# Competitive feed-forward of a fused transformer: two norms from one variance, bidders computed beside the bids

**Trace summary.** One profiled execution on the slowest core, in us unless ns is written; L12 is line 12 of the kernel. 1 busy time (PEld: TensorE's weight loads), 2 busy tenths in 40 slices (PEclk: granted clock), 3 DMA queues, 4 the chain that ended last, 5 costly groups with the idle time before them and its releaser, 6 DMA issues.

```text
span 408.0 us, 8933 instructions; the slowest of 8 cores (405.4 to 408.0 us)
## 1 busy us (share of the span) xinstructions
PE 365.8 (90%) x2982; PEld 254.8 (62%) x2982; DVE 174.0 (43%) x478; ACT 171.9 (42%) x392; POOL 32.2 (8%) x96
## 2 busy tenths in 40 slices
PE   1989998989998999998889889999999999888796
PEld 1777755667654476666557677877755476444574
DVE  1232383264366335921153232425266238665322
ACT  1545355363338332532641223216137434876231
POOL 0610100042011010000000000000010020100000
PEclk9999999999999999999999999789999999999999
DMA  7999930000000000000000000000000000000000
GB/s 180 321 288 206 346 132 2 2 2 2 0 2 2 2 0 2 2 2 0 2 1 2 0 2 2 0 2 1 2 1 2 2 2 2 2 2 4 1 2 13
DMA packets 4635, 15.65 MB, mean 38 GB/s; under 512 B 651, under 2 KB 2603, under 8 KB 3952
## 3 DMA queue, kind: packets, MB, share of 16 engines
q1 hardware_dynamic: 4592, 15.08, 13.0%
HBM read 14.95 MB, written 0.13 MB: 37 GB/s over the span
## 4 chain that ended last, share of the span: by engine, by line
PE 70%; DVE 11%; issue 8%; ACT 7%; DMA 1%; DVEq 1%; POOL 0%; ACTq 0%; SPq 0%; POOLq 0%
PE banks L363 12%; PE banks L450 7%; PE banks L744 4%; PE banks L634 4%; PE banks L544 3%; PE banks L375 3%; PE banks L758 2%; PE banks L779 2%; PE banks L368 2%; PE banks L627 2%; PE banks L1037 2%; PE banks L1090 2%; PE banks L1104 2%; DVE maxima L926 2%; DMA constants<-in_consts 1%
## 5 line engine op out<-in xcount | busy, mean ns | idle before, releaser
L363 PE MATMUL banks<-constants 128*128 128x256 bf16 x804 | 103.1, 278 | 0.4 <-ACT arena L1741 0.4
L363 PEld LDWEIGHTS banks<-constants 128*128 128x128 bf16 x804 | 79.3, 100 | 19.0 <-issue 3.3
L868 ACT ACTIVATE arena<-banks 128x512 f32<-128x512 f32 x80 | 44.8, 596 | 25.7 <-PE banks L661 21.9
L926 DVE TENSOR_REDUCE maxima<-banks 128x2 f32<-128x512 f32 x73 | 47.2, 686 | 16.7 <-PE banks L544 11.0
L544 PE MATMUL banks<-key_stacks,query_stacks 64*128 64x256 bf16 x192 | 34.4, 268 | 1.1 <-ACT query_stacks L513 0.8
L634 PE MATMUL banks<-query_stacks,key_stacks 64*128 64x256 bf16 x192 | 30.1, 266 | 4.6 <-ACT maxima_as_rows L853 2.5
L634 PEld LDWEIGHTS banks<-query_stacks,key_stacks 64*128 64x128 bf16 x192 | 14.3, 94 | 17.7 <-issue 17.4
L371 ACT ACTIVATE squared_tokens<-banks 128x256 f32<-128x256 f32 x14 | 5.4, 383 | 41.3 <-PE banks L368 41.3
L744 PE MATMUL banks<-arena,values_and_ones 128*32 128x256 f32 (+1 forms) x304 | 22.6, 381 | 0.0
L450 PE MATMUL banks<-query_parts,query_selectors 128*128 128x256 bf16 x144 | 20.6, 276 | 1.2 <-DVE query_parts L423 0.6
L513 ACT ACTIVATE query_stacks<-banks 128x512 bf16<-128x512 f32 (+1 forms) x26 | 13.4, 531 | 16.8 <-PE banks L450 16.4
(11 more groups left out here) (588 smaller groups left out, 621.0 us busy)
## 6 DMA issues: line engine op xcount, KB each, us to landing
weights<-in_w SPq DMA_DIRECT2D x2, 1378.0 KB, 28.9
weights<-in_w SPq DMA_DIRECT2D x1, 1636.0 KB, 20.3
weights<-in_w SPq DMA_DIRECT2D x1, 1635.5 KB, 14.6
alibi_offsets<-in_offsets SPq DMA_DIRECT2D x2, 512.0 KB
weights<-in_w SPq DMA_DIRECT2D x1, 962.0 KB, 25.8
weights<-in_w SPq DMA_DIRECT2D x1, 961.5 KB, 23.8
key_selectors<-in_kselect SPq DMA_DIRECT2D x1, 768.0 KB, 8.1
query_selectors<-in_qselect SPq DMA_DIRECT2D x1, 768.0 KB, 8.5
```

The lines of the kernel that those rows point to most:

```text
L363: nc.tensor.matmul(PS[:, bank, 0:T], ONES16[:, 0:128], ONES16[:, 0:T], start=True, stop=True)
L868: nc.scalar.activation(PT[:, n % 8, :], turned_bank(n), ACT.Exp, scale=scale).then_inc(heads_raised, 1)
L926: last = nc.vector.tensor_reduce(top, source.rearrange("p (q k) -> p q k", q=TT), AX.X, ALU.max)
```

**Timings so far.**

| what, slowest core | value |
|---|---|
| profiled execution / span of its slowest core | 409.51 us / 408.0 us |
| busy over the span: PE, VectorE, ScalarE, GpSimd | 365.8, 174.0, 171.9, 32.2 us |
| the stage of the change, from the centring matmul of its first norm (188.48) to that of the next layer (225.04) | 36.56 us |
| in that stage busy: PE, VectorE, ScalarE, GpSimd | 31.92, 12.14, 14.68, 0.00 us |
| in that stage the granted TensorE clock | 1.00 of full speed |
| fp32 matmul of 256 columns, start to start when back to back | 0.43 us |
| fp32 matmul of 7 columns, start to start | 0.22 us |
| dependent small VectorE operations, start to start | 0.27 us |
| ReLUs of 128x256 on ScalarE, start to start | 0.28 us |
| keep_warm matmul | 0.11 us |
| a table load of ScalarE, with the operation that calls for it | 1.28 + 0.20 us |

**Computes.**

```python
def _ln(x, w, b):
    m = jnp.mean(x, axis=-1, keepdims=True)
    v = jnp.var(x, axis=-1, keepdims=True)
    return (x - m) / jnp.sqrt(v + 1e-05) * w + b
xln = _ln(x, ln1_w, ln1_b)
att_out = jax.nn.sigmoid(xln @ Wr) * (xln @ Wv) @ Wo
rwkv_state = xln @ Ws
x = x + att_out
h = _ln(x, ln2_w, ln2_b)
conf_r = jax.nn.sigmoid(jnp.einsum('btc,ec->bte', h, conf_rwkv))
conf_t = jax.nn.sigmoid(h @ conf_trans)[..., None]
confidences = jnp.concatenate([conf_r, conf_t], axis=-1)
difficulty = jax.nn.sigmoid(h @ w_diff)[..., None]
affinity = h @ W_aff
bids = confidences * capital_shares * difficulty + affinity
winners = jnp.argmax(bids, axis=-1)
...
win_conf = jnp.take_along_axis(flat_conf, flat_w[:, None], axis=1)
scale = win_conf / (jax.lax.stop_gradient(win_conf) + 1e-06)
hr = jnp.square(jax.nn.relu(jnp.einsum('nc,ech->enh', flat_h, K_rwkv)))
out_rwkv = jnp.einsum('enh,ehc->enc', hr, V_rwkv)
out_trans = flat_h @ W1 * jax.nn.sigmoid(flat_state @ W2) @ W3
all_out = jnp.concatenate([out_rwkv, out_trans[None]], axis=0)
onehot = jax.nn.one_hot(flat_w, E, dtype=flat_h.dtype)
final = jnp.einsum('ne,enc->nc', onehot, all_out) * scale
return x + final.reshape(B, T, C)
...
x = x + _L1_ffn_ref(_layernorm(x, axis=-1), ...)
```

**Patch.** The first two norms take one variance: the second of two norms in a row is the centred input times a factor that a Ln with scale 1.00001 and bias 1e-10 gives, from the same average as the first norm's. The gains of the learned norms go into the VectorE multiply; their offsets are multiplied with the weights by single-column matmuls, and the results are added behind the projections as per-partition biases. The keys of both bidders use five banks in turn, even blocks are squared by GpSimd and odd ones by ScalarE, in place. The bidders' outputs and the third bidder's are computed without waiting for the bids, and each weighted term goes straight to the residual. The order of the small VectorE operations on the bids is changed (two fewer of them). The constant column `eps_twice` is new. All later semaphore counts are renumbered. The diff, cut:

```diff
-        def norm_invert(act, n, eps):
+        def norm_invert(act, n, eps, scale=1.0):
...
+            nc.scalar.activation(LOG[:, :], PS[:, VARIANCE, 0:T], ACT.Ln, bias=eps, scale=scale).then_inc(log_ready, 1)
...
+        def key_bank(i):
+            return PS[:, (2, 3, 1, CENTRED, VARIANCE)[i % 5], 0:T]
+        def multiply_key(pe, i):
+            if i >= 5:
+                pe.wait_ge(keys_rectified, i - 4)
+            nc.tensor.matmul(key_bank(i), W("f1_K", 128 * i, 128), XN[:, :], start=True, stop=True).then_inc(keys_multiplied, 1)
+        def rectify_key(act, i):
+            act.wait_ge(keys_multiplied, i + 1)
+            nc.scalar.activation(f1_key[:, i, :], key_bank(i), ACT.Relu, bias=F1_BIAS[:, 4 + i:5 + i]).then_inc(keys_rectified, 1)
+            if i % 2 == 1:
+                act.wait_ge(keys_rectified, i + 1)
+                nc.scalar.activation(f1_key[:, i, :], f1_key[:, i, :], ACT.Square).then_inc(keys_squared_by_scalar, 1)
+        def square_key(pool, i):
+            pool.wait_ge(keys_rectified, i + 1)
+            nc.gpsimd.tensor_tensor(f1_key[:, i, :], f1_key[:, i, :], f1_key[:, i, :], ALU.mult).then_inc(keys_squared_by_gpsimd, 1)
+        def bidder_outputs(pe, bidder, bank):
+            for i in range(4):
+                pe.wait_ge(keys_squared_by_scalar if i % 2 else keys_squared_by_gpsimd, 2 * bidder + i // 2 + 1)
+                last = nc.tensor.matmul(PS[:, bank, 0:T], W("f1_V", 512 * bidder + 128 * i, 128), f1_key[:, 4 * bidder + i, :],
+                                        start=(i == 0), stop=(i == 3))
+            last.then_inc(bidders_done, 1)
...
-                keep_warm(pe, 14, 7)
+                for i, (name, bias) in enumerate((("f1_r", "f1_b1"), ("f1_v", "f1_b1"), ("f1_s", "f1_b1"), ("f1_1", "f1_b2"))):
+                    nc.tensor.matmul(PS[:, 6, i:i + 1], W(name), C(bias), start=True, stop=True)
+                for i in range(8):
+                    last = nc.tensor.matmul(PS[:, 6, 4 + i:5 + i], W("f1_K", 128 * i, 128), C("f1_b2"), start=True, stop=True)
+                last.then_inc(f1_biases_ready, 1)
+                keep_warm(pe, 4, 7)
...
-                norm_centre(pe, Y[:, :])
-                keep_warm(pe, 6, 7)
-                norm_variance(pe, 8)
-                keep_warm(pe, 19, 7)
...
+                nc.tensor.matmul(PS[:, 2, 0:T], W("f1_r"), XN[:, :], start=True, stop=True).then_inc(f1_projected, 1)
+                nc.tensor.matmul(PS[:, 3, 0:T], W("f1_v"), XN[:, :], start=True, stop=True).then_inc(f1_projected, 1)
+                nc.tensor.matmul(PS[:, 0, 0:T], W("f1_s"), XN[:, :], start=True, stop=True).then_inc(f1_projected, 1)
+                keep_warm(pe, 12, 7)
+                pe.wait_ge(value_gated, 1)
+                nc.tensor.matmul(PS[:, 1, 0:T], W("f1_o"), f1_value, start=True, stop=True).then_inc(f1_projected, 1)
+                pe.wait_ge(f1_activated, 2)
+                pe.wait_ge(f1_biases_copied, 1)
+                nc.tensor.matmul(PS[:, 6, 0:T], W("f1_2"), f1_state, start=True, stop=True).then_inc(f1_projected, 1)
+                keep_warm(pe, 4, 7)
...
                 norm_centre(pe, Y[:, :])
                 keep_warm(pe, 5, 7)
-                norm_variance(pe, 9)
-                keep_warm(pe, 19, 7)
...
-                nc.tensor.matmul(PS[:, 0, 0:7], XN[:, 0:128], W("f1_bid"), start=True, stop=True)
-                nc.tensor.matmul(PS[:, 0, 8:15], XN[:, 128:256], W("f1_bid"), start=True,
...
-                nc.tensor.matmul(PS[:, 2, 0:T], W("f1_K", 0, 128), XN[:, :], start=True,
...
-                keep_warm(pe, 17, 7)
...
-                nc.tensor.matmul(PS[:, 3, 0:T], sel3[:, 0:128], f1_rows, start=True,
...
-                nc.tensor.matmul(PS[:, 0, 0:T], W("f1_V", 0, 128), f1_square[:, 0, :], start=True, stop=False)
...
-                nc.tensor.matmul(PS[:, 2, 0:T], W("f1_K", 512, 128), XN[:, :], start=True,
...
-                keep_warm(pe, 10, 7)
...
-                nc.tensor.matmul(PS[:, 2, 0:T], W("f1_V", 512, 128), f1_square[:, 0, :], start=True, stop=False)
...
-                keep_warm(pe, 24, 7)
+                norm_variance(pe, 8)
+                keep_warm(pe, 12, 7)
+                for t in range(TT):
+                    nc.tensor.matmul(PS[:, 0, 8 * t:8 * t + 7], C("f1_b2").to_broadcast([128, 128]), W("f1_bid"),
+                                     start=(t == 0), stop=False, skip_group_check=True)
+                pe.wait_ge(normed, 9)
+                for t in range(TT):
+                    last = nc.tensor.matmul(PS[:, 0, 8 * t:8 * t + 7], XN[:, 128 * t:128 * t + 128], W("f1_bid"),
+                                            start=False, stop=True, skip_group_check=True)
+                last.then_inc(f1_projected, 1)
+                for i in range(3):
+                    multiply_key(pe, i)
+                nc.tensor.matmul(PS[:, 7, 0:T], W("f1_1"), XN[:, :], start=True, stop=True).then_inc(f1_projected, 1)
+                for i in range(3, 8):
+                    multiply_key(pe, i)
+                pe.wait_ge(keys_rectified, 5)
+                bidder_outputs(pe, 0, CENTRED)
+                pe.wait_ge(bids_split, 4)
+                for t in range(TT):
+                    last = nc.tensor.transpose(PS[0:9, 0, 0:128].bitcast(BF16)[:, 128 * t:128 * t + 128], f1_parts[:, t, :],
+                                               ident16[:, :])
+                last.then_inc(bid_rows_turned, 1)
+                pe.wait_ge(hidden_gated, 1)
+                nc.tensor.matmul(PS[:, 7, 0:T], W("f1_3"), f1_hidden, start=True, stop=True).then_inc(bidders_done, 1)
+                pe.wait_ge(bid_rows_ready, 1)
+                pe.wait_ge(keys_rectified, 8)
+                nc.tensor.matmul(PS[:, 2, 0:T], sel3[:, 0:128], f1_rows, start=True, stop=True).then_inc(bids_spread, 1)
+                nc.tensor.matmul(PS[:, 3, 0:T], sel3[:, 256:384], f1_rows, start=True, stop=True).then_inc(bids_spread, 1)
+                nc.tensor.matmul(PS[:, 1, 0:T], sel3[:, 128:256], f1_rows, start=True, stop=True).then_inc(bids_spread, 1)
+                bidder_outputs(pe, 1, VARIANCE)
+                keep_warm(pe, 7, 6)
...
+                norm_invert(act, 7, C("eps_twice"), 1.0 + EPS)
+                nc.scalar.activation(INNER_LOG, PS[:, VARIANCE, 0:T], ACT.Ln, bias=C("eps")).then_inc(inner_logged, 1)
+                act.wait_ge(inner_logged, 1)
+                nc.scalar.activation(INNER_RSTD, INNER_LOG, ACT.Exp, scale=-0.5).then_inc(inner_inverted, 1)
+                load_table(ACT.Sigmoid, 16)
+                act.wait_ge(inner_inverted, 1)
+                act.wait_ge(f1_biases_copied, 1)
+                act.wait_ge(f1_projected, 1)
+                nc.scalar.activation(f1_sigmoid, PS[:, 2, 0:T], ACT.Sigmoid, bias=F1_BIAS[:, 0:1]).then_inc(f1_activated, 1)
+                act.wait_ge(f1_projected, 3)
+                nc.scalar.activation(f1_state, PS[:, 0, 0:T], ACT.Identity, bias=F1_BIAS[:, 2:3]).then_inc(f1_activated, 1)
+                load_table(ACT.Ln, 17)
...
                 norm_square(act, PS[:, CENTRED, 0:T])
                 norm_invert(act, 8, C("eps"))
-                load_table(ACT.Sigmoid, 16)
...
-                load_table(ACT.Ln, 17)
+                load_table(ACT.Sigmoid, 18)
+                act.wait_ge(f1_projected, 6)
+                nc.scalar.activation(f1_confidence, PS[:, 0, 0:16].rearrange("p (t e) -> p t e", t=2)[:, :, 0:4],
+                        ACT.Sigmoid).then_inc(f1_activated, 1)
+                for i in range(4):
+                    rectify_key(act, i)
+                nc.scalar.activation(f1_sigmoid, PS[:, 6, 0:T], ACT.Sigmoid).then_inc(f1_activated, 1)
+                for i in range(4, 8):
+                    rectify_key(act, i)
+                act.wait_ge(bidders_done, 1)
+                nc.scalar.activation(f1_outputs, PS[:, CENTRED, 0:T], ACT.Copy).then_inc(bidders_copied, 1)
+                act.wait_ge(bidders_done, 2)
+                nc.scalar.activation(f1_last_outputs, PS[:, 7, 0:T], ACT.Copy).then_inc(bidders_copied, 1)
+                act.wait_ge(bids_spread, 3)
+                nc.scalar.activation(f1_spread, PS[:, 1, 0:T], ACT.Copy).then_inc(bidders_copied, 1)
+                load_table(ACT.Ln, 19)
...
                 norm_square(act, PS[:, CENTRED, 0:T])
                 norm_invert(act, 9, C("eps"))
-                load_table(ACT.Sigmoid, 18)
...
-                nc.scalar.activation(f1_relu[:, 0, :], PS[:, 2, 0:T], ACT.Relu).then_inc(activation_ready, 1)
...
-                load_table(ACT.Ln, 19)
...
-                nc.scalar.activation(f1_part, PS[:, 3, 0:T], ACT.Copy).then_inc(copied_by_scalar, 1)
...
-                norm_square(act, PS[:, CENTRED, 0:T])
-                norm_invert(act, 10, C("eps"))
...
-                norm_scale(dve, 7, PS[:, CENTRED, 0:T], Y[:, :])
...
-                norm_scale(dve, 8, PS[:, CENTRED, 0:T], XN[:, :])
...
```

(100 more changed lines are left out.)

314 lines of the change are left out of this document (103 added, 211 removed).

**Outcome.** Change in run time: -3.0%.

The changed kernel takes 396.51 us (median of 4 runs, 396.18 to 397.18) beside 408.99 us for the kernel before (408.58 to 409.73): ratio 0.9695, 95% interval 0.9682 to 0.9707, 12.5 us less. The profiled execution took 397.18 us. Its cores span 392.4 to 395.6 us; those of the kernel before spanned 405.4 to 408.0. Three of all the executions told of here, one of the kernel before and two of experiments, ran with the cores of one die at a lower granted clock (0.83 to 0.92 on average) and took 427 to 439 us; no median here counts them.

A forecast was written before the change was run, and what follows sets the result against it. The prediction took a chain of waits at full TensorE clock to bound the stage. Norms 4.0 us plus bidders 9.2 us gave 13.2 us, so 409.05 becomes 396.0 us, range 394.0 to 399.0.

The forecast's parts named there:

- The kernel is bound by a chain of waits: Stage from one centring matmul to the next layer's, 36.56 us: no engine short of time, removed links count nearly whole.
- Norms: Stage start to the bids' matmul: second norm's 3.7 us round goes, bids start at 201.0 instead of 204.96, 4.0 us earlier.
- Bidders: From the bids' matmul to the next layer's centring: 20.1 us become about 10.9, saving 9.2 us.
- ScalarE's pace: Behind the bids: ScalarE is the longest, with eight ReLUs and four squares until about 6.5 us after the bids' start.
- The squares keep off the path: In the bidders' part: GpSimd needs 0.61 us for each of its four squares and keeps up.
- Nothing behind the stage changes: The kernel after the stage: no change there, so only the stage's 13.2 us count.
- The way to a slower kernel: Fewer warm matmuls: TensorE's clock halves in the stage's gaps, giving the 13 us back, near 410 us; slower: 0.03.

**Why the prediction was right in its time and wrong in some of its terms.**

**Main cause of the measured outcome.** The two 512-wide bidders no longer go one after the other behind the bids. With that order put back, the same operations and 57 more keep_warm matmuls in the waits, the kernel took 402.9 us instead of 396.5: 6.4 of the 12.5 us. In the trace of that run the stage was 6.3 us longer, of which the added fillers held the chain for 1.7 us and the order itself is worth some 4.6 us (an estimate from where TensorE could have started). The second cause is the norm round that is gone: with it put back alone the kernel took 400.3 us, 3.8 us more. In the trace of a core at full clock the 12.5 us of the stage add up as 3.7 for the round, 1.4 for the stretch from the inner residual's centring to the bids (5.17 to 3.74 us), 4.6 for the order, 4.0 for the rest of the bidders' part, less 1.2 that the bias matmuls and fillers cost. On the six cores whose clock fell the stage gave 10.9 us, and the rest of the kernel's 12.5 us came from outside it.

**The kernel is bound by a chain of waits, so removed links count nearly whole.** Held. A norm round of 3.7 us in the kernel before was worth 3.73 us in the trace, although ScalarE's two added functions, a table load and twelve matmuls were there to hide it. The added links counted too: the bias matmuls and fillers cost 1.16 us, of which the twelve fillers ahead of the output projection are 0.5 us (without them the inner residual is centred at 8.25 us instead of 8.74 at full clock).

**Norms: 4.0 us until the bids.** The prediction had the bids' matmul 4.0 us earlier. The steps were placed well at full clock: projections 4.8 us into the stage (measured 4.83), output projection 7.4 (7.44), centring of the inner residual 8.8 (8.74), bids 12.5 (12.48). That is two cores of eight. On the six others this term was mis-sized: the bids came at 14.2 us, 2.3 us earlier than before and not 4.0. The prediction had taken TensorE to run at full clock there. The granted clock fell to 0.50 behind the twelve single-column matmuls for the biases; with eleven of them replaced by 256-column matmuls of the same duration it stayed at 1.00 on all cores and the stage took 24.0 us.

**Bidders: 20.1 us become 10.9.** The stretch from the bids' matmul to the next centring was to shrink so; measured 11.53, so the term was 8.55 us and not 9.2. ScalarE's pace was set too fast: its ReLUs and squares were to end 6.5 us behind the bids and ended at 6.9. From one ReLU with a per-partition bias to the next it took 0.36 to 0.44 us, where the kernel before took 0.28 without the bias. One ScalarE function with such a bias took 0.46 to 0.48 us, one without it that reads a PSUM bank 0.36 to 0.39; the Trainium skill, page "ScalarE: Activation LUTs", section "What ACT_TABLE_LOAD costs", states that a per-partition operand adds about 0.09 us, and the trace agrees. The first outputs wait for the fifth ReLU and started 5.04 us behind the bids instead of 4.6. The sum had a slip as well: its steps (4.6, 1.7, 1.3, 0.3, 2.1, 1.1) add up to 11.1 us and not 10.9, and 409.05 less 13.2 is 395.9.

**The squares keep off the path.** That GpSimd keeps up was right, but in the new order the squares' move is no part of the gain: with all eight on VectorE the kernel took 397.1 us with an interval that covers 396.5. In the old order it may be: with the old order and all squares on VectorE the weights were split 1.5 us later than with the old order alone, and only the added fillers hid this (402.2 and 402.9 us).

**Nothing behind the stage changes.** True of the instructions. The times there moved a little all the same: the mean core was 0.4 us shorter behind and 0.7 us ahead. So the stage saved 10.9 us on six cores and 12.5 on two, against 13.2 forecast, and the kernel saved 12.5 with help from outside the stage. Between the slowest cores of the two profiles (408.0 and 395.6 us) 10.9 us lie in the stage and 2.4 behind it, and 0.9 were lost ahead of it. The part behind it depends on a second fall of the clock, which differs from core to core (179.2 to 183.0 us over all cores and kernels); the 0.7 us ahead are not explained. That the total came within 0.7 us of the forecast was partly luck: on the slowest core the stage alone gave 2.3 us less than forecast. With that alone 409.05 would have become 398.2 us, still inside the stated range of 394.0 to 399.0.

**The way to a slower kernel.** The prediction named one: the granted clock falls to half in the gaps that missing warm matmuls leave, and gives the 13 us back. The clock did fall, but not for the reason it gave: not in gaps, but in a stretch where TensorE is busy all the time, behind its single-column matmuls. It cost 1.7 us and not 13.

**What stays open.** The rest of the bidders' part, 2.3 us between the kernel before and the run with the old order, or some 4.0 us by the estimate above, was not isolated. The squares' engine, two small operations fewer and their new order, and the terms added straight to the residual (two VectorE operations behind the last output instead of three) are what differs there. No run put the old order back without fillers that hold the chain. Nor was it shown why equal instructions fall in clock on six cores and not on two.

**What to carry to other kernels.**

When a stage is a chain of waits, ask first which links only follow from the program's order (a bank, a row of weights, the previous branch) and compute independent branches beside each other: here that was worth some 4.6 us of the 12.5 with every operation kept, while moving the squares to idle engines was worth nothing once the order was new. When a run puts waits back, look whether fillers that were added with them hold the chain: here they made up 1.7 of 6.3 us and hid the cost of another change. Fold a bias into single-column matmuls only with an eye on the clock, and read the granted clock core by core, since the slowest core sets the time. A gain of 1 to 2 us in one stage can vanish when another fall of the clock elsewhere decides which core is last.

**What the runs showed of the hardware.**

**The clock can fall while TensorE is busy.** In windows with 2.00 us busy of 2.00 the granted clock went to 0.50 behind 24 single-column instructions, and, in a later place, among matmuls of 33 columns. At half clock twelve keep_warm matmuls took up to 2.44 us instead of 1.47.

**A GpSimd operation can hold up a VectorE operation.** On the slowest core of the changed kernel, in the timeline:

```profile
205.39 0.61 POOL L1197 TENSOR_TENSOR arena<-arena 128x256 f32<-128x256 f32 x1 [29.95 <-ACT arena L1190]
205.58 0.44 DVE L2159 TENSOR_TENSOR small_arena<-small_arena 128x6 f32<-128x6 f32 x1
...
206.97 0.61 POOL L1197 TENSOR_TENSOR arena<-arena 128x256 f32<-128x256 f32 x1 [0.97 <-ACT arena L1190]
206.99 0.61 DVE L2170 CAST small_arena<-small_arena 128x6 bf16<-128x6 f32 x1
```

Two small VectorE operations that take 0.17 us elsewhere took 0.44 and 0.61 us and ended as GpSimd's multiply ended (206.00 and 207.58 us). With the squares on VectorE and GpSimd idle both took 0.17 us. GpSimd's four multiplies took 0.61 us each. The Trainium skill, page "SBUF — State Buffer", section "Who interferes with whom", says that GpSimd and a VectorE operation that has two inputs in SBUF, or that runs in a mode with two ports as a cast can, block each other for a whole instruction; the trace agrees, with VectorE as the one that waited. It cost the weights' chain about 0.7 us, off the path here.
